# Five products of up to 128 rows in place of six of 96 in a folded convolution

### What does this kernel compute?

```python
xz = x @ in_proj_w.T
x_conv, z = jnp.split(xz, 2, axis=-1)
xc = jnp.swapaxes(x_conv, 1, 2)
xc = jax.lax.conv_general_dilated(xc, conv_w, window_strides=(1,), padding=[(1, 1)], feature_group_count=384, ...)
u = jnp.swapaxes(jax.nn.silu(xc + conv_b[None, :, None]), 1, 2)
...
y_gated = y_scanned * z
```

### What was edited?

The 192 input features are split as 128 and 64 in place of 96 and 96. `hx` holds features 0 to 127 in its first half; in the second half the last 64 features stand twice, in partitions 0 to 63 as before and in partitions 64 to 127 shifted by one column. A product over the 128 partitions of the second half is then the sum of two taps, and a fifth product of 64 rows adds the third. `inT3` holds the five sets of weights. The second transpose writes 128 features, from 64 to 191; its last 64 rows are copied twice by ScalarE, in two instructions, with a semaphore `rest_ok` for the first of them. The weights of kind `z` are split in the same way. The host passes the input weights with the last 64 rows twice. The diff follows whole but for one semaphore's declaration.

```diff
--- before.py
+++ after.py
@@ -63,18 +63,18 @@
 
 
         s2c = ExitStack()
-        inT_z = sb(s2c, "inT_z", [DH, 2, J * 128])
+        inT_z = sb(s2c, "inT_z", [128, 2, J * 128])
         xpT_s = sb(s2c, "xpT_s", [128, J, xpT.shape[2]])
         dtT_s = sb(s2c, "dtT_s", [dtT.shape[0], J * 128])
         outT_s = sb(s2c, "outT_s", [128, J, D])
-        inT3 = sb(s2c, "inT3", [DH, 2, 3, J * 128])
+        inT3 = sb(s2c, "inT3", [128, 5, J * 128])
         dwb = sb(s2c, "dwb", [128, J])
         dtb = sb(s2c, "dtb", [128, 2 * J])
         a_neg = sb(s2c, "a_neg", [128, 2 * J, NS])
         dsk = sb(s2c, "dsk", [128, 2 * J])
         dsum = sb(s2c, "dsum", [128, J])
         diag_d = sb(s2c, "diag_d", [128, J, 128])
-        hx = [sb(s2c, f"hx{p}", [DH, 2, L + 2]) for p in range(2)]
+        hx = [sb(s2c, f"hx{p}", [128, 2, L + 2]) for p in range(2)]
 
         convT_s = sb(s2c, "convT_s", [128, KC, D])
         posb = sb(s2c, "posb", [R0, 2, D])
@@ -91,8 +91,8 @@
 
 
         s0 = ExitStack()
-        inT_x = sb(s0, "inT_x", [DH, 2, J * 128])
-        dwr = sb(s0, "dwr", [DH, 3, J * 128])
+        inT_x = sb(s0, "inT_x", [128, 2, J * 128])
+        dwr = sb(s0, "dwr", [128, 3, J * 128])
         emb_bias = sb(s0, "emb_bias", [R0, 2, D])
         alog = sb(s0, "alog", [128, 2 * J, NS])
         s0.close()
@@ -249,7 +250,7 @@
         W1_DMAS = 6
         W2_DMAS = 11
         W3_DMAS = 3
-        SET2 = 14
+        SET2 = 16
         CONSTS = 12
         ROUTE_HOT = 7
         ROUTE_SLOT = 27
@@ -627,7 +628,11 @@
                     act.activation(h0[0:ROWS[j], j, :], m[0:ROWS[j], 0:D], ACT.Copy,
                                    accum_out=lst[0:ROWS[j], 0, j:j + 1]).then_inc(misc_free, 1)
                 elif kind == "t":
-                    act.activation(hx[p][:, j, 1:L + 1], m[0:DH, 0:L], ACT.Copy).then_inc(misc_free, 1)
+                    if j == 0:
+                        act.activation(hx[p][:, 0, 1:L + 1], m[:, 0:L], ACT.Copy).then_inc(misc_free, 1)
+                    else:
+                        act.activation(hx[p][0:64, 1, 1:L + 1], m[64:128, 0:L], ACT.Copy).then_inc(rest_ok, 1)
+                        act.activation(hx[p][64:128, 1, 0:L], m[64:128, 0:L], ACT.Copy).then_inc(misc_free, 1)
                 elif kind == "z":
                     if j == 0 and not is_first(b):
                         act.wait_ge(gated, b)
@@ -845,15 +850,20 @@
                     if j == 0:
                         pe.wait_ge(ln1, LN_OPS * b + LN_OPS)
                     for t in range(3):
-                        mm = pe.transpose(m[0:DH, OFF[t]:OFF[t] + ROWS[t]], xn[0:ROWS[t], t, DH * j:DH * j + DH],
-                                          ident[0:ROWS[t], 0:ROWS[t]])
+                        o = slice(OFF[t], OFF[t] + ROWS[t])
+                        if j == 0:
+                            mm = pe.transpose(m[:, o], xn[0:ROWS[t], t, 0:128], ident[0:ROWS[t], 0:ROWS[t]])
+                        else:
+                            mm = pe.transpose(m[:, o], xn[0:ROWS[t], t, D - 128:D], ident[0:ROWS[t], 0:ROWS[t]])
                 elif kind == "x":
                     if j == 0:
                         pe.wait_ge(misc_free, x_ready)
-                    for h in range(2):
-                        for w in range(3):
-                            mm = pe.matmul(m[:, 0:L], inT3[:, h, w, 128 * j:128 * j + 128], hx[p][:, h, w:w + L],
-                                           start=(h == 0 and w == 0), stop=(h == 1 and w == 2))
+                        pe.wait_ge(rest_ok, b + 1)
+                    c = slice(128 * j, 128 * j + 128)
+                    for w in range(3):
+                        pe.matmul(m[:, 0:L], inT3[:, w, c], hx[p][:, 0, w:w + L], start=(w == 0), stop=False)
+                    pe.matmul(m[:, 0:L], inT3[:, 3, c], hx[p][:, 1, 0:L], start=False, stop=False)
+                    mm = pe.matmul(m[:, 0:L], inT3[0:64, 4, c], hx[p][0:64, 1, 2:2 + L], start=False, stop=True)
                 elif kind == "s":
                     if j == 0:
                         pe.wait_ge(ln2, LN2_OPS * b + LN2_OPS)
@@ -868,7 +878,8 @@
                                            start=(h == 0), stop=(h == 1), skip_group_check=True)
                 elif kind == "z":
                     for h in range(2):
-                        mm = pe.matmul(m[:, 0:L], inT_z[:, h, 128 * j:128 * j + 128], hx[p][:, h, 1:L + 1],
+                        k0 = (128, 64)[h]
+                        mm = pe.matmul(m[:, 0:L], inT_z[0:k0, h, 128 * j:128 * j + 128], hx[p][0:k0, h, 1:L + 1],
                                        start=(h == 0), stop=(h == 1))
                 elif kind == "dt" or kind == "bc":
                     if kind == "dt":
@@ -1033,13 +1044,15 @@
                 dve.tensor_tensor(posb[0:ROWS[t], t, :], posb[0:ROWS[t], t, :], emb_bias[0:ROWS[t], t, :], ALU.add)\
                    .then_inc(posb_ok, 1)
             dve.wait_ge(w2_in, 16 * W2_DMAS)
-            for h in range(2):
-                for w in range(3):
-                    dve.tensor_tensor(inT3[:, h, w, :], inT_x[:, h, :], dwr[:, w, :], ALU.mult).then_inc(set2, 1)
+            for w in range(3):
+                dve.tensor_tensor(inT3[:, w, :], inT_x[:, 0, :], dwr[:, w, :], ALU.mult).then_inc(set2, 1)
+            for q, n, w in ((0, 3, 0), (64, 3, 1), (0, 4, 2)):
+                dve.tensor_tensor(inT3[q:q + 64, n, :], inT_x[q:q + 64, 1, :], dwr[q:q + 64, w, :], ALU.mult).then_inc(set2, 1)
             for p in range(2):
-                dve.memset(hx[p][:, :, 0:L + 2:L + 1], 0.0).then_inc(set2, 1)
+                dve.memset(hx[p][:, 0, 0:L + 2:L + 1], 0.0).then_inc(set2, 1)
+                dve.memset(hx[p][0:64, 1, 0:L + 2:L + 1], 0.0).then_inc(set2, 1)
             dve.tensor_tensor(dsum[:, :], dsk[:, 0:J], dsk[:, J:2 * J], ALU.add).then_inc(set2, 1)
-            dve.wait_ge(set2, 10)
+            dve.wait_ge(set2, 12)
             dve.wait_ge(posb_ok, 2)
             dve.tensor_scalar(a_neg[:, :, :], a_neg[:, :, :], -1.0, None, ALU.mult).then_inc(set2, 1)
             dve.wait_ge(gp_set, 4)
@@ -1215,6 +1228,8 @@
     def by_block(a, *rest):
         return np.asarray(a).reshape(-1, 128, *rest).transpose(1, 0, *range(2, 2 + len(rest)))
 
+    inT = np.asarray(L0_attn_in_proj_w).T
+
     arrays = {
         "patches": patches,
         "txt": np.asarray(txt),
@@ -1222,8 +1237,8 @@
         "conv_bias": np.broadcast_to(np.asarray(L0_tok_conv_b), (128, D)),
         "cls": np.asarray(L0_tok_cls_token)[0],
         "pos": np.asarray(L0_tok_pos_emb)[0],
-        "inT": np.asarray(L0_attn_in_proj_w).T.reshape(2, DH, -1).transpose(1, 0, 2),
-        "dw_rows": np.broadcast_to(np.asarray(L0_attn_conv_w).reshape(J * 128, 3).T, (DH, 3, J * 128)),
+        "inT": np.stack([inT[0:128], np.concatenate([inT[128:], inT[128:]])], axis=1),
+        "dw_rows": np.broadcast_to(np.asarray(L0_attn_conv_w).reshape(J * 128, 3).T, (128, 3, J * 128)),
         "dw_b": by_block(L0_attn_conv_b),
         "xpT": xpT,
         "dtT": dtT,
```

More of the change, by code:

```diff
@@ L202, in early_fusion_kernel @@
         misc_free = sem("misc_free")
+        rest_ok = sem("rest_ok")
         sg_exp = sem("sg_exp")
```

### What did one profiled run look like?

One profiled execution on the slowest core, in us unless ns is written; L12 is line 12 of the kernel. 1 busy time (PEld: TensorE's weight loads), 2 busy tenths in 40 slices (PEclk: granted clock), 3 DMA queues, 4 the chain that ended last, 5 costly groups with the idle time before them and its releaser, 6 DMA issues. The chain is left out here.

```text
span 3286.0 us, 43602 instructions
## 1 busy us (share of the span) xinstructions
PE 3043.1 (93%) x10960; PEld 1886.9 (57%) x10960; DVE 2768.2 (84%) x2242; ACT 2229.8 (68%) x5704; POOL 2783.9 (85%) x1264
## 2 busy tenths in 40 slices
PE   6899999999999999999999999999999986799998
PEld 4555555555555555655555555655555543466665
DVE  2999999999999999999999999999999997722222
ACT  4777777877877777777777777777777764022222
POOL 3999999999999999999999999999999994733333
PEclk8998999999999999999999999999999998899999
DMA  5233333333333333333333333333333334011111
GB/s 179 104 119 125 130 129 129 129 129 128 118 125 119 129 129 129 128 129 129 128 115 125 116 121 125 121 128 129 129 129 122 119 119 126 15 52 57 56 54 44
DMA packets 63395, 375.20 MB, mean 114 GB/s; under 512 B 8790, under 2 KB 33936, under 8 KB 46544
## 3 DMA queue, kind: packets, MB, share of 16 engines
q1 hardware_dynamic: 54736, 351.26, 30.7%
q0 software_dynamic: 8512, 22.42, 2.3%
HBM read 342.98 MB, written 30.68 MB: 114 GB/s over the span
## 5 line engine op out<-in xcount | busy, mean ns | idle before, releaser
L525 POOL TENSOR_TENSOR dbu_s<-rows_bc,du 128x1644 f32<-128x1644 f32 x512 | 1727.3, 3388 | 35.5 <-POOL hp L537 26.5
L753 ACT ACTIVATE da_ps<-delta,a_neg 128x274 f32<-128x274 f32 x3072 | 1340.8, 479 | 395.8 <-DVE hc L1078 309.1
L1067 DVE TENSOR_TENSOR_SCAN da_ps<-da_ps,dbu_s 128x825 f32<-128x825 f32 x704 | 1314.3, 1867 | 61.0 <-ACT da_ps L753 60.9
L914 PE MATMUL y_ps<-hc,ident 128*128 128x512 f32 (+1 forms) x2816 | 1167.6, 546 | 62.6 <-DVE hc L1078 62.6
L914 PEld LDWEIGHTS y_ps<-hc,ident 128*128 128x128 f32 x2816 | 536.7, 200 | 559.1 <-issue 418.0
L1078 DVE TENSOR_TENSOR hc<-da_ps,rows_bc 128x822 f32<-128x822 f32 x704 | 714.3, 1015 | 75.0 <-PE y_ps L914 2.8
L1067 DVE TENSOR_TENSOR_SCAN dbu_s<-da_ps,dbu_s 128x825 f32<-128x825 f32 x320 | 597.4, 1867 | 13.8 <-ACT da_ps L753 13.8
L537 POOL TENSOR_TENSOR hp<-dbu_s,rows_bc 128x822 f32<-128x822 f32 x320 | 570.0, 1781 | 35.3 <-DVE dbu_s L1067 35.3
L909 PE MATMUL y_ps<-hp,ident 128*128 128x512 f32 (+1 forms) x1280 | 504.4, 516 | 0.0
L909 PEld LDWEIGHTS y_ps<-hp,ident 128*128 128x128 f32 x1280 | 249.7, 195 | 209.6 <-issue 166.1
L584 POOL DMA_INDIRECT out<-o_s,idx_u x76 | 75.0, 987 | 251.7 <-DVE o_s L1181 247.4
(11 more groups left out here) (145 smaller groups left out, 2930.0 us busy)
## 6 DMA issues: line engine op xcount, KB each, us to landing
rows_bc<-bc_rows SPq DMA_DIRECT2D x128, 2192.0 KB, 9.0
xt<-in_patches SPq DMA_DIRECT2D x32, 591.0 KB, 3.7
h<-h_s SPq DMA_DIRECT2D x32, 222.8 KB
xh<-h SPq DMA_DIRECT2D x32, 222.8 KB
rows_bc<-in_w SPq DMA_DIRECT2D x2, 3072.0 KB, 16.9
rows<-xh SPq DMA_DIRECT2D x32, 148.5 KB
rows<-xh SPq DMA_DIRECT2D x32, 147.0 KB
rows<-xh SPq DMA_DIRECT2D x32, 115.5 KB
```

What stands on the lines that cost most here:

```text
L525: gp.tensor_tensor(dbu_s[:, s:s + 2, :, 1:LP], b_all[k][:, n:n + 2, :].unsqueeze(2).to_broadcast([128, 2, J, L]), du[:, k, :, :].unsqueeze ...
L753: e = act.activation(da_ps[:, u % 2, LP * j + 1:LP * j + LP], delta[:, k, j, :], ACT.Exp, scale=a_neg[:, J * k + j, n:n + 1])
L914: mm = pe.matmul(y_ps[:, a:b], ident[:, :], hc[:, (dve_units(0, u) + 2 * ND * p) % RING, a:b], start=False, stop=last)
L1067: dve.tensor_tensor_scan(o, a, b, 0.0, ALU.mult, ALU.add).then_inc(scan_ok, 1)
```

### What were the times without the change?

| what | before |
|---|---|
| time, median of 3 runs | 3288.4 us |
| time of the profiled execution | 3289.2 us |
| span of the profiled execution | 3286.0 us |
| TensorE busy | 3043.1 us (93%) |
| VectorE busy | 2768.2 us (84%) |
| ScalarE busy | 2229.8 us (68%) |
| GpSimd busy | 2783.9 us (85%) |
| mean granted TensorE clock | 0.951 |

### Faster or slower?

The edit cost 0.83% of the run time.

The changed kernel takes 3315.1 us (3314.3 to 3316.1, four runs) against 3289.4 us (3288.0 to 3291.7, four runs): ratio 1.0083, 95% interval 1.0067 to 1.0098 (the quotient of the two medians is 1.0078). It is 26 us slower. The spans of the profiled executions are 3314.0 and 3286.0 us.

What follows compares the result with a forecast made beforehand. The prediction took VectorE to bound the 32 blocks, hiding nearly all of TensorE's 45 us saving. From 3288.4 us it took 1.2 us for the setup and 3 us for fewer stalls: 3284 us, between 3267 and 3298.

Steps and rivals of the forecast that it cites:

- The sum 3288.4 - 1.2 - 3: Whole kernel: starting time 3288.4 us, less 1.2 us in the setup and 3 us of stalls, giving 3284 us.
- VectorE bounds the blocks: Inside the 32 blocks: VectorE is the limit, not TensorE, so nearly none of TensorE's 45 us reaches the end.
- 992 of 1,000 us: Inside the blocks: VectorE's two scans, multiplication and gate, 491 + 224 + 266 and 11 us.
- TensorE is relieved of 1.4 us a sequence: Folded convolution in each block: three of 18 products removed at about 0.47 us each, 45 us in all.
- What TensorE does in the blocks is hidden: Inside the blocks: VectorE is full, so nearly none of the 45 us saved on TensorE reaches the end.
- Some stalls behind ScalarE fewer, 3 us: VectorE near unit 26, at TensorE's low clock: 1.6 us stalls vanish in 2 or 3 blocks, 3 us.
- the harmless case: Blocks where TensorE's granted clock falls earlier, costing nothing; expected somewhat more often after the change.
- The reason given for this, less work of TensorE: In each block: with 1.4 us less work TensorE idles more and earlier, moving the low clock to the harmless place.
- The setup gains 1.2 us: Setup, where VectorE waits 45.9 us for the first exponential: fewer products gain about 1.5 us, the copy returns 0.3.
- The way to the other side: In the blocks: low clock causes 8 to 14 more 1.6 us stalls, plus wider transposes; about 3304 us; slower 0.22.

### Why was the prediction wrong?

The prediction forecast 3284 us, from a relief of TensorE that is mostly hidden and a few stalls fewer. Measured were 3315.1 us, outside its range. In what follows a sequence (the prediction calls it a block) is 32 units of VectorE, a unit is one scan with what belongs to it, the gate is the product with `z` that closes a sequence and runs just after the next one has begun, and a place is a number in VectorE's compiled instruction list.

**The step that was missing, and the main cause.** The sum 3288.4 - 1.2 - 3 held only a gain in the setup and waits inside the sequences. It put the two VectorE instructions that the setup gained at nothing. They move VectorE's loop of 334 instructions from place 243 to 245, and at each of the loop's 12 jumps back VectorE then stands for 3.1 us: 37.6 us. These gaps are read as its instructions being fetched again, since 60 more instruction packets come with them, five for each jump. That the place decides is shown from both sides. With two instructions taken out of the setup and the new products left, the kernel took 3274.6 us; with two instructions added to the setup of the old kernel and nothing else, it took 3317.6 us, with 37.8 us of the same gaps. With 90 short memsets more ahead of the loop (place 336) the changed kernel took 3271.2 us and had no gap; with 40 or 158 more (286 and 404, one run each) it had the 60 packets and gaps of 26.0 and 25.5 us again. The Trainium skill, "Runtime: NRT & Kernel Launch", section "Instruction fetch mechanics", describes the mechanism: the sequencer streams instructions by its own DMA queue, and a taken branch to a target outside the window that it holds forces a fetch before execution goes on. The trace agrees, by the packets at the jump. The section speaks of blocks of 16 KiB, of 256 instructions; here the packets of this queue are 8192 bytes (only those of the other instruction queue, q8, are 16384), and the gap at place 404 doesn't fit blocks of 256 and fits blocks of 128, so the measurement is followed.

**VectorE bounds the blocks.** Right: a sequence with neither gap nor stall takes 83.0 us before and after. Its 992 of 1,000 us are too much, since they add instructions that overlap by some 0.08 us; VectorE was busy 958.7 us of that stretch. A gap on VectorE shows in the time, but not one for one, as it also moves the other waits: the 37.8 us in the old kernel cost 28 us (waits for ScalarE from 28.8 to 23.4, of the gate from 12.5 to 8.8), the 37.6 us in the changed kernel 40 us (waits for ScalarE from 15.4 to 23.8). So the 26 us of loss are 40 us for the gaps, less the 15 us by which the changed kernel without them is faster than the old one.

**TensorE is relieved of 1.4 us a sequence.** Missed. A product over 64 rows doesn't cost what one over 96 or 128 costs: its matmul has a mean of 443 ns against 394 to 400, and from start to start the product ahead of it takes 0.56 us and it takes 0.65, where a product of 96 rows took 0.46. Six products of 96 took 2.77 us a channel block, five new ones take 2.59 to 2.70, so about 0.4 us a sequence in place of 1.4. The products of kind z, split as 128 and 64 rows too, went from 0.97 to 1.25 us a channel block, which gives back 0.8 us a sequence. By these times TensorE has 0.4 us more to do in a sequence, not 1.4 us less. Its busy time still fell from 3043.1 us to 3029.3 with the gaps removed, in a trace in which its mean granted clock was 0.955 and not 0.951.

**What TensorE does in the blocks is hidden.** Right for the products of the old and of the changed kernel, too sweeping in general. With a sixth product of zeros, 1.4 us a sequence, the changed kernel without the gaps went from 3274.6 to 3323.1 us. For 16 us of this the traces show how: a channel block then takes 3.1 us and VectorE's unit only 2.9; ScalarE, in order, waits for the block and is late with the exponential. By these two numbers the old 2.77 us were an estimated 0.13 us below that edge. A further 22 us are stalls near the end of a sequence, where TensorE's clock was at 0.50 for 10.2 us in 20 sequences in place of 9.

**Some stalls behind ScalarE fewer, 3 us.** Right in direction, too small. With the gaps removed these waits fell from 28.8 to 15.4 us, and the kernel is 14.8 us faster than before (ratio 0.9957, 0.9941 to 0.9974). Sequences with a stall of 1.6 us went from 17 to 9. In the trace such a sequence has TensorE's granted clock at 0.50 (1.2 GHz) for 10.2 us, beginning 64 to 66 us after the gate at its start. In the others the clock is there for 3.4 or 6.8 us, from about 65 us on in most and from 49 to 51 us on in some, and the wait is 0.4 us at most. So the harmless case is mostly a shorter stretch of low clock and only in part an earlier one; the earlier ones did become more, from 4 sequences to 12. The reason given for this, less work of TensorE, doesn't hold by the starts above, and why the stretches changed isn't settled.

**The setup gains 1.2 us.** Not seen: VectorE's first wait was 45.9 us before, 47.9 after, and 45.5 to 48.5 in the other kernels, the one with the old products and two memsets more among them (48.5).

**The way to the other side.** The prediction's slower case, 3304 us by more stalls at low clock, had the sign and not the cause: those waits fell, from 28.8 to 23.8 us.

### What carries over to other kernels?

A change's setup code counts if an engine's loop comes after it: compare the place of each engine's loop and the number of instruction packets in the two profiles, and read an "issue" gap at the jump back as code being fetched. Here a loop of 334 instructions had gaps of 26 to 38 us in all or none by its place alone, so a variant should be judged only with its loops on the same side of the edge; folding three setup instructions into one won 40 us. Count a product by its start-to-start time in the trace, with the change of rows between neighbours in it, and compare it with the unit of the engine that is the limit.

### What did the runs show of the hardware that was not expected?

- VectorE stood 3.1 to 3.4 us at a jump back with its loop at place 245, and 2.0 to 2.4 us with it at 286 and 404; ScalarE, whose loop of 490 instructions is longer, has a gap of about 1.3 us at its jumps in the kernel before too (15.1 us in 12), hidden there by VectorE's own work.
- A float32 product of 64 rows between products of 128 took longer (0.65 us from start to start) than one of 128 (0.46 us), and also lengthened the product ahead of it (0.56 us). TensorE's weight loads show idle time at both changes of the row count, here in the changed kernel without the gaps (0.36 us ahead of the loads for 64 rows, and again ahead of the next for 128):

```profile
1082.07 0.29 PEld L866 LDWEIGHTS misc<-hx,inT 64*128 64x128 f32 x2 [0.36 <-issue]
1082.73 1.22 PEld L864 LDWEIGHTS misc<-hx,inT 128*128 128x128 f32 x6 [0.36 <-issue]
```

- Two instructions more in the setup, far from the loop's jump, changed the time by 28 us (3289.5 to 3317.6) in the old kernel and by 40 us (3274.6 to 3315.1) in the changed one.
